# The end of a transformer-block kernel: last gate products reordered, last chunk finished in two halves

**Trace summary.** One profiled execution on the slowest core, in us unless ns is written; L12 is line 12 of the kernel. 1 busy time (PEld: TensorE's weight loads), 2 busy tenths in 40 slices (PEclk: granted clock), 3 DMA queues, 4 the chain that ended last, 5 costly groups with the idle time before them and its releaser, 6 DMA issues.

```text
span 340.4 us, 6309 instructions
## 1 busy us (share of the span) xinstructions
PE 308.3 (91%) x1884; PEld 223.3 (66%) x1884; DVE 283.3 (83%) x562; ACT 215.4 (63%) x403; POOL 206.6 (61%) x295
## 2 busy tenths in 40 slices
PE   1786998989999999989999999999999989999973
PEld 1655775777767776766766767766767646776731
DVE  6689787888888888888738799998799999999981
ACT  4635877887878788876665745554665833463531
POOL 2175557474746758478690477648966735757670
PEclk9969999999999999999999999999999997999995
DMA  6910000200000000000000411011224213122200
GB/s 174 323 63 3 5 2 5 65 2 4 4 2 5 2 2 2 1 4 3 4 2 0 125 66 62 34 62 62 62 66 92 62 35 92 33 77 78 94 0 31
DMA packets 9435, 15.39 MB, mean 45 GB/s; under 512 B 3096, under 2 KB 3616, under 8 KB 9280
## 3 DMA queue, kind: packets, MB, share of 16 engines
q1 hardware_dynamic: 9264, 14.80, 14.4%
q10 hardware_dynamic: 144, 0.26, 0.3%
HBM read 13.67 MB, written 1.12 MB: 43 GB/s over the span
## 4 chain that ended last, share of the span: by engine, by line
PE 49%; DVE 25%; issue 10%; POOL 8%; ACT 4%; DMA 2%; SPq 1%; POOLq 1%; ACTq 0%; DVEq 0%
PE bank L1251 8%; PE bank L1223 8%; PE bank L1157 6%; PE bank L1159 6%; PE bank L1158 6%; PE bank L1235 5%; DVE M L877 5%; PE bank L1434 4%; DVE F L1081 3%; DVE F L1089 3%; DVE F L1129 3%; POOL F L539 2%; POOL F L548 2%; DMA xs<-in_x 2%; DVE F L1092 1%
## 5 line engine op out<-in xcount | busy, mean ns | idle before, releaser
L877 DVE TENSOR_REDUCE M<-bank 128x2 f32<-128x512 f32 x128 | 85.8, 683 | 19.9 <-PE bank L1223 19.2
L627 ACT ACTIVATE F<-bank 128x512 f32<-128x512 f32 x128 | 73.6, 599 | 10.5 <-PE bank L1235 8.8
L548 POOL TENSOR_TENSOR F<-F 128x512 f32<-128x512 f32 x35 | 46.1, 1316 | 55.1 <-DVE F L1129 41.6
L1223 PE MATMUL bank<-Kx,Qst 128*128 128x512 f32 x128 | 59.8, 469 | 6.7 <-DVE M L877 6.4
L743 ACT ACTIVATE F<-bank,b 128x512 f32<-128x512 f32 x36 | 24.8, 689 | 52.9 <-PE bank L1159 52.9
L1235 PE MATMUL bank<-Qst,Kx 128*128 128x256 f32 x256 | 51.9, 285 | 0.0
L1235 PEld LDWEIGHTS bank<-Qst,Kx 128*128 128x128 f32 x256 | 46.9, 189 | 5.7 <-ACT F L627 0.6
L539 POOL TENSOR_TENSOR F<-F,cwB 128x512 f32<-128x512 f32 x32 | 46.9, 1466 | 0.0
L458 POOL TENSOR_SCALAR Kx<-stage,cols 128x256 fp32r<-128x256 f32 x96 | 45.3, 491 | 0.0
L455 POOL TENSOR_TENSOR Qst<-stage,zcol 128x256 fp32r<-128x256 f32 x24 | 14.7, 614 | 44.3 <-DVE stage L860 44.3
L1434 PE MATMUL bank<-F,w 128*128 128x512 f32 x72 | 38.7, 621 | 3.1 <-DVE F L1148 1.8
(11 more groups left out here) (144 smaller groups left out, 626.0 us busy)
## 6 DMA issues: line engine op xcount, KB each, us to landing
cwB<-cw_scratch SPq DMA_DIRECT2D x32, 256.0 KB, 3.1
F<-in_w SPq DMA_DIRECT2D x1, 2304.0 KB, 9.9
Qst<-mhl SPq DMA_DIRECT2D x64, 4.0 KB
out_y<-ga_b SPq DMA_DIRECT2D x4, 256.0 KB, 3.4
xs<-in_x SPq DMA_DIRECT2D x3, 256.0 KB, 5.3
w<-in_w SPq DMA_DIRECT2D x1, 576.0 KB, 10.8
ga_b<-ga_scratch SPq DMA_DIRECT2D x1, 512.0 KB, 4.8
xs<-in_x ACTq DMA_DIRECT2D x1, 256.0 KB, 3.9
```

Source lines behind the costliest of these rows:

```text
L548: pool.tensor_tensor(av[r], X[r], sg[r], ALU.mult).then_inc(a_ready, 1)
L627: act.activation(pt[i % PE_RING], bank[ST_BANK + i % 2][:], ACT.Exp, scale=SCALE)\
L877: dve.tensor_reduce(out=M[:, par, i % 2, 2 * (i // 2):2 * (i // 2) + 2], in_=bank[S_BANK + i % 2][:].rearrange("p (a k) -> p a k", a=2), a ...
L1223: pe.matmul(bank[S_BANK + i % 2][:], Qst[par][:, g, qt * P:(qt + 1) * P], Kx[:, par, 2 * pair:2 * pair + 2, :].rearrange("p a b -> p (a b) ...
```

**Starting point.**

| what | value |
|---|---|
| median of three runs (lowest, highest) | 341.45 us (341.22, 344.01) |
| the profiled execution: its time, its span | 342.21 us, 340.4 us |
| TensorE busy, whole span | 308.3 us, 91% |
| VectorE busy, whole span | 283.3 us, 83% |
| TensorE's second layer of expert 7, last chunk | starts 330.01, 1.13 us |
| ScalarE's scaling of the last chunk, two instructions | starts 334.78, 1.02 us |
| VectorE's last residual add, 128 x 512 | starts 337.01, 0.69 us |
| last store, 256 KB, from issue to landing | 2.3 us |

**Computes.**

```python
h = _layernorm(x) * (1 + cb) + sb
h1 = einsum('td,efd->etf', h, w1) + b1        # 8 experts and one shared
h3 = einsum('td,efd->etf', h, w3) + b3
a = swiglu(h1 * h3)                # g = min(even, 7); l = clip(odd, -7, 7)
                                   # g * sigmoid(1.702 g) * (l + 1)
y = einsum('etf,edf->etd', a, w2) + b2
routed = sum_e cw[t, e] * y[e, t]  # cw: top-2 routing weights
x = x + gb * (routed + shared)
```

**Modification.** In the last chunk GpSimd's routing product of expert 8 comes ahead of the gate product of expert 7. The last chunk's scaling signals after each of its two halves (256 tokens). TensorE transposes each half as it comes, the first into bank 7 and the second into bank 0, which the first layer has left by then. VectorE adds the residual half by half, and SyncE stores each half with a transfer of its own.

```diff
+        LAST_Z_BANK = (Z_BANK, S_BANK)
...
-            store(NC - 1)
-            sp.wait_ge(dram_out, NC * DMA)
+            for k in range(CW // S):
+                t = (NC - 1) * CT + k * TB
+                sp.wait_ge(yo_ready, NC + k)
+                sp.dma_start(y_d[:, t:t + TB, :], yo[:, k * TB:(k + 1) * TB, :]).then_inc(dram_out, DMA)
+            sp.wait_ge(dram_out, (NC + 1) * DMA)
...
             for c in range(NC):
                 for n in range(NX):
+                    if (c, n) == (NC - 1, NX - 1):
+                        expert(c, n)
+                        gate(c, n - 1)
+                        continue
                     if n > 0 or c > 0:
                         gate(c, n - 1) if n > 0 else gate(c - 1, NX - 1)
                     expert(c, n)
...
-                last.then_inc(z_ready, 1)
+                    if c == NC - 1 or k == CW // S - 1:
+                        last.then_inc(z_ready, 1)
...
-            finish(NC - 1)
+            dve.wait_ge(dram_out, DMA * (NC - 1))
+            for k in range(CW // S):
+                t = (NC - 1) * CT + k * TB
+                dve.wait_ge(zT_done, NC + k)
+                dve.tensor_tensor(yo[:, k * TB:(k + 1) * TB, :],
+                                  bank[LAST_Z_BANK[k]][:, k * S:(k + 1) * S].rearrange("p (t d) -> p t d", t=TB),
+                                  xs[:, t:t + TB, :], ALU.add).then_inc(yo_ready, 1)
...
-            backT(NC - 1)
+            pe.wait_ge(pl_ready, NX * NC - 1)
+            for k in range(CT):
+                if k % TB == 0:
+                    pe.wait_ge(z_ready, NC + k // TB)
+                last = pe.transpose(bank[LAST_Z_BANK[k // TB]][:, k * P:(k + 1) * P], zb[:, k * P:(k + 1) * P], ident[:])
+                if k % TB == TB - 1:
+                    last.then_inc(zT_done, 1)
```

**Effect.** About level: a run takes 0.37% less time than it did.

The changed kernel takes 339.83 us (median of 20 runs, 339.34 to 342.59) beside 341.65 us of the kernel before (20 runs, 340.0 to 344.4). The ratio is 0.9963, with a 95% interval of 0.9947 to 0.9978: 1.26 us less (0.0037 x 341.65), between 0.75 and 1.81. The profiled execution took 339.47 us, with a span of 337.7 us. The two medians alone differ by 1.82 us. Single runs of a kernel lie up to 4.4 us apart (before) and 3.3 us apart (after), so small steps are read from the traces, and then looked for in the medians.

The account below looks back on a forecast made before the run. After the last first-layer product no engine is full and one chain of dependent steps sets the end; 1.2 + 0.65 + 0.8 + 0.3 = 2.95 us takes 341.45 to 338.5 us, 8 times in 10 between 337.6 and 339.7.

Parts of the forecast that it names:

- A gain within 1%: Whole kernel: a time within 1% of before, chance 0.66; faster by over 1% had 0.32, slower by over 1% 0.02.
- the forecast 2.95: End of the kernel: total gain of 2.95 us, summed as 1.2 + 0.65 + 0.8 + 0.3.
- The last product starts 1.2 us earlier: TensorE's second-layer product of expert 8: GpSimd's swapped order lets it start at about 331.75 where it was 332.94.
- the 0.93 us that the forecast read as the length of expert 8's clamp: VectorE before its last weighted sum: clamp taken to end at 330.24, so the sum runs to 330.95.
- The last product takes 1.13 us in place of 1.80: TensorE's product of expert 8: at 331.75 the clock before was still whole, so 0.65 us more gain.
- The rival that was put down: TensorE before expert 7: idling 2.1 us, not 1.3, lowers the clock before both products, leaving 0.5 us of the swap's gain.
- The halved tail saves 0.8 us, the store 0.3: After the last product: transposes 1.11 to about 0.6, VectorE's add 0.69 to about 0.38; last store's landing 0.3 shorter.
- the forecast 0.38: VectorE's residual add in the tail: about 0.38 us of its 0.69 left in the chain after halving.
- the 0.65 us for the clock: TensorE's last product: gain expected from running at the whole clock, 1.13 us where it took 1.80.

**Why the prediction was too fast.**

**The outcome and its cause.** 338.5 us was forecast, between 337.6 and 339.7; 339.83 was measured, just outside. A gain within 1% had been given the highest chance, and it came. The gain is smaller than forecast, as far as the traces show, because moving GpSimd's routing product of expert 8 ahead of its gate product of expert 7 (the swap) placed that gate product beside VectorE's weighted sum of expert 8, which is in the chain that sets the end. The sum then took 1.63 us in place of 0.69. With the gate product cut to 64 of its 512 columns the sum took 0.69 again, the end came 0.95 us earlier in the trace, and the kernel took 338.72 us. In the trace of the changed kernel the end comes 2.25 us earlier, 0.70 less than the forecast 2.95; the earlier start of the last product, 0.47 us in place of 1.2, is short by 0.73. The times gained less than the trace, 1.26 to 1.82 us; why is argued below and not shown.

**"The last product starts 1.2 us earlier": the step that failed.** The forecast took GpSimd and VectorE to run side by side at their lengths of before: the sum to begin at the end of VectorE's second clamp of expert 8 (it clamps twice for each expert) and to take 0.69 us. It did begin there, and even earlier than forecast, since that clamp took 0.71 us and not 0.93. But the sum ended only 0.54 us after GpSimd's gate product had ended. TensorE's last product started 4.46 us after the first clamp of expert 8, where it had been 4.93: 0.47 us of the 1.2 were left. In the kernel before, the sum of each of the last experts had to wait for GpSimd's product and so began after it; its row of 0.69 us was the length without a neighbour, and the swap took that condition away. The Trainium skill, in "SBUF — State Buffer", section "Who interferes with whom", states that a VectorE instruction with two inputs in SBUF contends with a GpSimd instruction that reads SBUF, and that whichever came first holds the other back. The trace agrees for VectorE behind GpSimd: both of the sum's tensor inputs lie in SBUF, it came 0.35 us after the gate product (329.60 and 329.25), and it ended after it. For GpSimd behind VectorE the trace shows less: GpSimd's routing product took only 0.19 us more, with 0.52 us of VectorE's sum of expert 7 still to run.

The kernel before already showed such waits. These rows, from earlier in its trace, are of the second clamp without a GpSimd product beside it, and of a VectorE instruction on 32 columns that began during GpSimd's routing product:

```profile
273.60 0.43 DVE L1092 TENSOR_SCALAR F<-F 128x512 f32<-128x512 f32 x1
...
278.19 1.47 POOL L539 TENSOR_TENSOR F<-F,cwB 128x512 f32<-128x512 f32 x1
278.43 1.27 DVE L1002 SCALAR_TENSOR_TENSOR xn<-hf,xn 128x32 f32<-128x32 f32 x1
```

The small instruction has two tensor inputs in SBUF, as the sum has. It took 1.27 us and ended 0.04 us after the product, where one of the same line on 96 columns took 0.25. Of the 36 second clamps 30 began well within GpSimd's gate product; they took 0.75 to 0.97 us and ended 0.27 to 0.29 us after it. The other six took 0.43. So the 0.93 us that the forecast read as the length of expert 8's clamp was also a wait: it ended 0.29 us after the gate product (330.24 and 329.95), and in the changed kernel 0.28 us after the routing product (329.57 and 329.29).

**"The last product takes 1.13 us in place of 1.80": right in size, on too simple a ground.** It took 1.12. The forecast reasoned that at its new start the clock had still been whole before. In the kernel before, TensorE did one product of 1.13 us between 328.7 and 332.9 us, and at about 333.3 the granted clock went from 1.00 to 0.50, that is from 2.4 to 1.2 GHz. In the changed kernel two products, 2.24 us of work, lie between 328.2 and 333.1, and the clock stays whole until about 336.3. Counted from the end of the first clamp of expert 8, the clock fell after 5.3 us before and after 8.7 us in the changed kernel, and there the last product ended after 5.58 us. So the product did not merely come ahead of a fall that stayed in its place; the fall itself came later. Ten extra products whose results nothing reads, put in the gaps of the kernel before, which move nothing else forward, gave the same clock: the last product took 1.12 us, and the median was 340.94 beside 341.75 us. The single parts agree: with the swap alone the clock stayed whole, with the halved tail alone it didn't (last product 2.06 us). The Trainium skill, in "TensorE: Matmul & The Clock Gate", Part 1, says that the gate of TensorE's clock follows how busy the engine has recently been. The traces agree: without the extra products the clock fell at about 333.3, with them it was 1.00 in every stretch up to 337. The rival that was put down, that longer idling before expert 7 would lower the clock earlier, did not come: TensorE idled 2.53 us there instead of 1.33, and kept the clock. Both products then followed with 0.15 us between them, where it had been 1.81 us; that this closeness is what kept the clock is likely, but no run tests it by itself.

**"The halved tail saves 0.8 us, the store 0.3": right in kind, somewhat too large.** With only the last chunk finished in two halves, the stretch from the end of the last product to the end of the span fell from 5.66 to 4.79 us, 0.87 where 1.1 was forecast. From the end of ScalarE's scaling to the end of VectorE's last add it fell from 1.90 to 1.23 us (0.67 where 0.8 was forecast), and from there to the end of the span from 2.70 to 2.50 us (0.20 where 0.3 was), although the last store itself landed in 1.9 us instead of 2.3. VectorE's add of a half took 0.42 us and not the forecast 0.38. In the changed kernel the stretch was 4.56 us, since there the transposes also ran at the whole clock.

**From the trace to the medians.** Over the end of the program the trace of the changed kernel gains 2.25 us: 0.47 from the earlier start, 0.68 from the shorter last product, 1.10 from the tail. The medians differ by 1.82 us, and the ratio says 1.26 (0.75 to 1.81). The likely reason is the clock, which isn't the same in every run. The profiled run of before, from which the 0.65 us for the clock were taken, was one with a mean granted clock of 0.974. Of 30 later runs of that kernel 4 had 0.981 or more (median 340.81 us). Of the 12 runs with the ten extra products 10 had it, of the 12 with the swap alone 9, of the 12 with the halved tail alone 3. Of 20 runs of the changed kernel 13 had it (median 339.74 us), and 4 had 0.968 and took 341.83 to 342.59 us. Where the clock fell in those runs no trace shows, so this part is argued and not shown. Among the runs with 0.981 or more, 340.81 and 339.74, the gain is 1.07 us. That is near the 1.21 by which the end of the changed kernel, from the first clamp of expert 8 to the end of the span (10.14 us), is shorter than that of the kernel before with the ten extra products (11.35 us).

**What to carry to other kernels.**

Before an instruction of one engine is moved to an earlier place, list what will run beside it and beside whatever it pushed back: a duration read while a neighbour stood still is not the duration beside that neighbour. In a chain that sets the end, VectorE's instructions over SBUF should not become ready during a GpSimd product that they don't need; here such a meeting cost a sum 0.94 us. An instruction's shortest row beside its usual one (0.43 and 0.95 us for a clamp) shows in the trace of before whether it is being held. At the end of a program, where TensorE works in short bursts, look at the granted clock of the last bursts: a whole clock there can be worth as much as bringing them forward (0.68 and 0.47 us here).

**What the runs showed of the hardware that was not expected.**

VectorE's sum of two SBUF inputs beside a running GpSimd product was not slowed in proportion but held back: 1.63 us in both kernels with the swap, ending 0.54 us after the product (331.23 and 330.69 in the changed kernel). Beside a product of 64 columns that had 0.14 us left to run (329.65 and 329.79) it lost nothing: 0.69 us, ending 0.55 us after the product. VectorE's clamp, with one tensor input, was held too: 0.43 us alone, 0.75 to 0.97 where it began within a gate product of the kernel before.

In the other direction the loss was small. GpSimd's routing product of expert 8 started 0.16 us after VectorE's sum of expert 7 (327.64 and 327.48) and took 1.65 us, where the same product of the experts before took 1.46: 0.19 us more, although the sum had 0.52 us left to run.

Unread products on TensorE, put where it waits anyway, made a kernel faster: in the trace 0.68 us in its last product and 0.45 us in its transposes, 0.8 us in the median.
